# Attention value product: third product on 128 weight columns, and high and low parts transposed by separate transfers

**Trace summary.** One profiled execution on the slowest core, in us unless ns is written; L12 is line 12 of the kernel. 1 busy time (PEld: TensorE's weight loads), 2 busy tenths in 40 slices (PEclk: granted clock), 3 DMA queues, 4 the chain that ended last, 5 costly groups with the idle time before them and its releaser, 6 DMA issues. The chain is left out here.

```text
span 1263.5 us, 19636 instructions
## 1 busy us (share of the span) xinstructions
PE 1149.0 (91%) x5700; PEld 661.0 (52%) x5700; DVE 929.2 (74%) x1705; ACT 718.1 (57%) x969; POOL 336.7 (27%) x403
## 2 busy tenths in 40 slices
PE   3849999999999999999999999999999975999991
PEld 2724555555555455555555554555555463777760
DVE  6468768776877777687768777776877348888885
ACT  2445757666675766667666757666676331444440
POOL 3140114011411321150114113211500141247761
PEclk8969999999999999999999999999999856999996
DMA  9977978886897789788968978897889579213336
GB/s 150 183 157 133 184 143 155 175 162 133 166 188 151 151 157 182 143 157 168 170 136 166 185 151 154 154 183 142 158 153 163 104 185 329 88 55 101 102 88 220
DMA packets 574779, 196.58 MB, mean 156 GB/s; under 512 B 543184, under 2 KB 566416, under 8 KB 574480
## 3 DMA queue, kind: packets, MB, share of 16 engines
q1 hardware_dynamic: 565776, 171.94, 67.3%
q0 software_dynamic: 8960, 24.13, 9.3%
HBM read 51.32 MB, written 14.68 MB: 52 GB/s over the span
## 5 line engine op out<-in xcount | busy, mean ns | idle before, releaser
L661 DVE CUSTOM_DVE_ANT_0 pr<-slot,mask 128x1024 f32<-128x1024 f32 x256 | 312.3, 1221 | 180.6 <-PE slot L496 160.3
L673 DVE SCALAR_TENSOR_TENSOR parts<-pr,parts 128x1024 f16<-128x1024 f32 x256 | 307.4, 1242 | 7.9 <-ACT parts L577 7.7
L515 PE MATMUL po<-turned,v 128*64 128x256 f16 x1024 | 305.7, 299 | 0.0
L566 ACT ACTIVATE pr<-pr,nbias 128x2048 f32<-128x2048 f32 x128 | 256.4, 2003 | 79.7 <-DVE nbias L666 71.2
L514 PE MATMUL po<-turned,v 128*128 128x256 f16 x1024 | 283.8, 277 | 17.7 <-DMA turned<-parts 17.7
L516 PE MATMUL po<-turned,v 128*128 128x256 f16 x1024 | 291.3, 285 | 0.0
L577 ACT ACTIVATE parts<-pr 128x1024 f16<-128x1024 f32 x256 | 256.7, 1047 | 22.1 <-DMA turned<-parts 17.0
L402 POOL TENSOR_TENSOR xacc<-xacc,y 128x512 f32<-128x512 f32 x64 | 82.9, 1295 | 582.5 <-ACT y L589 582.5
L495 PE MATMUL slot<-kh,q 128*128 128x512 f32 x512 | 220.4, 431 | 9.6 <-PE slot L441 4.7
L515 PEld LDWEIGHTS po<-turned,v 128*64 128x64 bf16 x1024 | 109.0, 106 | 196.3 <-issue 167.6
L496 PE MATMUL slot<-kl,q 128*128 128x512 f32 x512 | 205.3, 401 | 0.0
(11 more groups left out here) (168 smaller groups left out, 1272.0 us busy)
## 6 DMA issues: line engine op xcount, KB each, us to landing
w<-in_L_ffn_expert_w_dram SPq DMA_DIRECT2D x16, 384.0 KB, 10.1
mask<-in_adj_dram POOLq DMA_DIRECT2D x4, 1024.0 KB, 28.5
v_all<-turned SPq DMA_DIRECT2D x4, 1024.0 KB, 10.4
turned<-parts SPq DMA_TRANSPOSE x256, 4.5
raw_v<-v_all SPq DMA_DIRECT2D x7, 512.0 KB, 3.8
kh<-kh POOLq DMA_DIRECT2D x14, 256.0 KB, 2.8
kl<-kl POOLq DMA_DIRECT2D x14, 256.0 KB, 2.8
w<-in_L_ffn_expert_w_dram SPq DMA_DIRECT2D x16, 192.0 KB, 10.5
```

What stands on the lines that cost most here:

```text
L515: pe.matmul(o[0:DK, :], v[:, kt, 2 * DK:3 * DK], high, start=False, stop=False)
L566: act.activation(pr[:, i, :], pr[:, i, :], ACT.Exp, bias=nbias[:, i:i + 1], scale=EXP_SCALE, accum_out=rsum[:, m % 2, j:j + 1]).then_inc(s ...
L661: dve.tensor_tensor_reduce(pr[:, i, cols], slots[k % NS][:, :], mask[:, qt, cols], 1.0, -3.0e38, ALU.add, ALU.max, mx[:, i, half:half + 1] ...
L673: dve.scalar_tensor_tensor(parts[:, u % 4, 1, :], pr[:, (2 * m + j) % 4, cols], LIFT, parts[:, u % 4, 0, :], ALU.mult, ALU.subtract).then_ ...
```

**Timings so far.**

| | before |
|---|---|
| median of 3 runs | 1265.24 us |
| the profiled execution, its time | 1265.26 us |
| its span in the profile | 1263.5 us |
| granted TensorE clock, mean | 0.948 |
| busy: TensorE, VectorE, ScalarE, GpSimd | 1149.0, 929.2, 718.1, 336.7 us |
| value products (lines 514, 515, 516), 1024 of each, mean of one | 277, 299, 285 ns |
| transposing transfers | 256, median 4.5 us from issue to landing |

**Computes.**

```python
keys = jnp.einsum('nj,hjk->hnk', node_matrix, Wks)
queries = jnp.einsum('nj,hjk->hnk', node_matrix, Wqs)
values = jnp.einsum('nj,hjk->hnk', node_matrix, Wvs)
atts = jnp.einsum('hqk,hmk->hqm', queries, keys) / key_dim ** 0.5
atts = atts - 1e+16 * (1.0 - adj)[None, :, :]
atts = jax.nn.softmax(atts, axis=-1)
return jnp.einsum('hqm,hmk,hko->qo', atts, values, Wo)
```

**Modification.** The values' layout becomes, for each two key tiles, seven blocks of 64 columns: first, second and third part of the even tile, a block of zeros, then third, first and second part of the odd tile. So each third part has a block of zeros beside it, and the third product takes 128 weight columns (third and zeros, or zeros and third) and writes all 128 output partitions. For odd tiles the order is zeros, third, so that tile's third part is added to the second half of the output. The zeros are written once. The transfer of a half tile becomes two of 128 x 1024, one for the high part, issued once that is written, and one for the low part; the waits on transposed halves count 32 in place of 16.

```diff
--- before.py
+++ after.py
@@ -62,7 +62,7 @@
         kh = sb("kh", [P, N], F32R)
         kl = sb("kl", [P, N], F32R)
         q = sb("q", [P, N], F32R)
-        v = sb("v", [P, NT, 3 * DK], BF16)
+        v = sb("v", [P, NT // 2, 7, DK], BF16)
         pr = sb("pr", [P, 4, N])
         parts_at = nc.sbuf_base
         parts = sb("parts", [P, 4, 2, SLOT_W], F16)
@@ -73,7 +73,7 @@
         wh = sb("wh", [P, J, 2, DK], F32R)
         wl = sb("wl", [P, J, 2, DK], F32R)
         raw_v = sb("raw_v", [P, NT, DK])
-        rest_v = sb("rest_v", [P, QT, DK])
+        rest_v = sb("rest_v", [P, QT // 2, 2, DK])
         raw_o = sb("raw_o", [P, D])
         woh = sb("woh", [P, D], F32R)
         wol = sb("wol", [P, D], F32R)
@@ -131,6 +131,7 @@
         s_turned = [[[sem(f"s_turned{a}{j}{half}") for half in range(2)] for j in range(2)] for a in range(2)]
         s_pv_half = sem("s_pv_half")
         s_pv = sem("s_pv")
+        s_zero_v = sem("s_zero_v")
         s_oh = sem("s_oh")
         s_ol = sem("s_ol")
         s_rinv = sem("s_rinv")
@@ -212,7 +213,7 @@
             return sum(FIRST <= k[0] < FIRST + BODY for k in d)
 
         PER = dict(copies=32, half_tile=4 * BODY, tile=2 * BODY, pair=BODY, slot=per(SLOT), buf=per(SLOT) // NS, hi=per(HI),
-                   two_hi=2 * per(HI), turn=16 * BODY // 2, v=16, head=1, raw=16, head2=2, wo=32)
+                   two_hi=2 * per(HI), turn=32 * BODY // 2, v=16, head=1, raw=16, head2=2, wo=32)
         assert PER["slot"] % NS == 0 and BODY % 4 == 0
 
         def attention(eng, step, keys):
@@ -280,13 +281,14 @@
             def turn(p, j, half, off):
 
                 u = 4 * p + 2 * j + half
-                sp.wait_ge(s_low, u + 1 + off["half_tile"])
-                if p >= 2:
+                for part, made in enumerate((s_high, s_low)):
+                    sp.wait_ge(made, u + 1 + off["half_tile"])
                     sp.sem_inc(s_sync_tick)
-                    sp.wait_ge((s_pv_half, s_pv)[half], p - 1 + off["pair"])
-                sp.sem_inc(s_sync_tick)
-                out_ = turned[:, p % 2, half, :, :, j * P:(j + 1) * P].rearrange("p c k n -> p (c k) n")
-                sp.dma_start_transpose(out_, parts[:, u % 4, :, :].rearrange("p c n -> p (c n)")).then_inc(s_turned[p % 2][j][half], 16)
+                    if p >= 2 and part == 0:
+                        sp.wait_ge((s_pv_half, s_pv)[half], p - 1 + off["pair"])
+                        sp.sem_inc(s_sync_tick)
+                    out_ = turned[:, p % 2, half, part, :, j * P:(j + 1) * P]
+                    sp.dma_start_transpose(out_, parts[:, u % 4, part, :]).then_inc(s_turned[p % 2][j][half], 16)
 
             def step(n, off):
                 c, h = n % PAIRS, n // PAIRS
@@ -344,17 +346,18 @@
             def split_v(part, raw, before):
 
 
-                ts = slice(part * QT, (part + 1) * QT)
-                first, second, third = (v[:, ts, i * DK:(i + 1) * DK] for i in range(3))
+                ts = slice(part * QT // 2, (part + 1) * QT // 2)
+                first, second, third = v[:, ts, 0:6:5, :], v[:, ts, 1:7:5, :], v[:, ts, 2:5:2, :]
+                raw = raw.rearrange("p (t s) k -> p t s k", s=2)
                 pool.tensor_copy(first, raw).then_inc(s_v, 1)
                 pool.wait_ge(s_v, before + 1)
-                pool.tensor_tensor(rest_v[:, :, :], raw, first, ALU.subtract).then_inc(s_v, 1)
+                pool.tensor_tensor(rest_v[:, :, :, :], raw, first, ALU.subtract).then_inc(s_v, 1)
                 pool.wait_ge(s_v, before + 2)
                 pool.sem_inc(s_pool_tick)
-                pool.tensor_copy(second, rest_v[:, :, :]).then_inc(s_v, 1)
+                pool.tensor_copy(second, rest_v[:, :, :, :]).then_inc(s_v, 1)
                 pool.wait_ge(s_v, before + 3)
                 pool.sem_inc(s_pool_tick)
-                pool.tensor_tensor(third, rest_v[:, :, :], second, ALU.subtract).then_inc(s_v, 1)
+                pool.tensor_tensor(third, rest_v[:, :, :, :], second, ALU.subtract).then_inc(s_v, 1)
 
             zero = dict.fromkeys(PER, 0)
             split_qk(0, zero)
@@ -364,6 +367,7 @@
             pool.tensor_copy(wvh[:, :], wv_raw).then_inc(s_wv, 1)
             pool.wait_ge(s_wv, 1)
             pool.tensor_tensor(wvl[:, :], wv_raw, f32(wvh[:, :]), ALU.subtract).then_inc(s_wv, 1)
+            pool.memset(v[:, :, 3, :], 0.0).then_inc(s_zero_v, 1)
             for t in range(TC, NT):
                 diagonal(t)
             split_wo(0, zero)
@@ -502,6 +506,7 @@
                         if kt == 0:
                             if m == 0:
                                 pe.wait_ge(s_vcopied, NT)
+                                pe.wait_ge(s_zero_v, 1)
                             if m >= 2:
                                 pe.wait_ge(s_ol, m - 1 + off["pair"])
                         if kt % QT == 0 and m % PAIRS == 0:
@@ -509,11 +514,14 @@
                             pe.wait_ge(s_v, 16 * (m // PAIRS) + 4 * (kt // QT + 1) + off["v"])
                         if kt % HK == 0:
                             for jt in range(2):
-                                pe.wait_ge(s_turned[m % 2][jt][half], 16 * (m // 2 + 1) + off["turn"])
+                                pe.wait_ge(s_turned[m % 2][jt][half], 32 * (m // 2 + 1) + off["turn"])
                         high, low = (turned[:, m % 2, half, c, kt % HK, :] for c in range(2))
-                        pe.matmul(o, v[:, kt, 0:2 * DK], high, start=(kt == 0), stop=False)
-                        pe.matmul(o[0:DK, :], v[:, kt, 2 * DK:3 * DK], high, start=False, stop=False)
-                        last = pe.matmul(o, v[:, kt, 0:2 * DK], low, start=False, stop=(kt == NT - 1))
+                        pair_at, third_at = ((0, 2), (5, 3))[kt % 2]
+                        two = v[:, kt // 2, pair_at:pair_at + 2, :].rearrange("p s k -> p (s k)")
+                        third = v[:, kt // 2, third_at:third_at + 2, :].rearrange("p s k -> p (s k)")
+                        pe.matmul(o, two, high, start=(kt == 0), stop=False)
+                        pe.matmul(o, third, high, start=False, stop=False)
+                        last = pe.matmul(o, two, low, start=False, stop=(kt == NT - 1))
                         if kt == HK - 1:
                             last.then_inc(s_pv_half, 1)
                         elif kt == NT - 1:
@@ -570,7 +578,7 @@
                         u = 4 * m + 2 * j + half
                         cols = slice(half * SLOT_W, (half + 1) * SLOT_W)
                         if m >= 1:
-                            act.wait_ge(s_turned[(m - 1) % 2][j][half], 16 * ((m - 1) // 2 + 1) + off["turn"])
+                            act.wait_ge(s_turned[(m - 1) % 2][j][half], 32 * ((m - 1) // 2 + 1) + off["turn"])
                         if m == 0 and j == 0 and half == 0:
                             act.wait_ge(s_vall, NT)
                         act.wait_ge(s_prob, 2 * m + j + 1 + off["tile"])
```

**Predicted.** The tensor engine was taken to bound the 64 pairs at 13.2 us each, then transfers at 11.1 to 11.5 us; 64 times 1.7 to 2.1 us, 110 to 135 us, comes off, giving 1,145 us, range 1,092 to 1,215 us.

**Outcome.** The edit saved 7.1% of the run time.

The changed kernel takes 1174.21 us in the median of 4 runs (1172.76 to 1176.11), the kernel before beside it 1265.79 us: the ratio is 0.9287, with a 95% interval of 0.9255 to 0.9319. That is 91.6 us less, where 120 were predicted; the time lies inside the predicted range.

A forecast was written before the change was run, and what follows sets the result against it.

The forecast's parts named there:

- TensorE set the pace before: In the 64 query-tile pairs, the tensor engine is busy 822 of 842 us; 128 columns everywhere save about 195 us.
- The length of the stretch: The 64 pairs of query tiles run from 88 to 930 us, about 13.2 us each.
- Transfers as the next limit: In the pairs, transfers that can't be packed closer hold a pair at 11.1 to 11.5 us; 110 to 135 us come off.
- Halves take near half: On the transfer queue, part of the 2.1 us median issue is waiting, so half-size transfers take near half.
- The slower outcome of which I warned: On the transfer queue, cost per transfer makes eight issues take 16.8 us a pair, about 1,495 us total; slower: chance 0.08.
- The earlier start of the high part wasn't needed: In the transposing transfers, starting the high part earlier hides latency but isn't needed while there are four buffers.
- GpSimd's part: Zeroing and the values' new layout lie on GpSimd, which is busy for only 186 of 842 us.

**Why the gain came, and why it was 92 us and not 120.**

**The main cause.** A value product with 64 weight columns between two with 128 cost TensorE 0.22 us per key tile, and with 128 columns in all three products that cost is gone: starts that were 0.20, 0.23 and 0.12 us apart are all 0.11 us apart. With the wider third product alone, and the transfers left as they were, the kernel took 1155.8 us in place of 1264.8 us, 109 us less. Splitting the transfers then takes 18 us back, which gives the 1174.2 us of the change as made. Of the 28 us missing from the 120 forecast, these 18 are one part; the other 11 are missing with the wide product alone.

The weight loads (PEld) show where the 0.22 us lay. In the kernel before, near the product starts of 503.35 (L515), 503.58 (L516) and 503.69 us (L514):

```profile
503.34 0.11 PEld L515 LDWEIGHTS po<-turned,v 128*64 128x64 bf16 x1 [0.21 <-issue]
503.57 0.10 PEld L516 LDWEIGHTS po<-turned,v 128*128 128x128 bf16 x1
503.59 0.10 PEld L514 LDWEIGHTS po<-turned,v 128*128 128x128 bf16 x1
```

In the changed kernel, for the product that starts at 514.41 us (L523):

```profile
514.30 0.10 PEld L523 LDWEIGHTS po<-turned,v 128*128 128x128 bf16 x1
```

Between two products of 128 columns the load starts 0.10 to 0.11 us ahead of its product, beside the product before it. The load of the 64-column product, and that of the product behind it, start only 0.01 us ahead, so both loads lie in the open; 106 and 96 ns in the mean, they make up, as an estimate, 0.20 of the 0.22 us. The Trainium skill, "TensorEngine Tiling (Array Packing)", Key Properties, says that changing the tiling mode drains TensorE; the spacings of 0.20 and 0.23 us before and after each 64-column product, beside 0.11 us elsewhere, agree with it. The load of 64 columns was no shorter, either: 106 ns in the mean, beside 98 ns for 128. The Trainium skill, "TensorE: Matmul & The Clock Gate", on the weight-path modes, has the fast weight load on only with 128 weights of a type other than FP32, and the trace agrees. No run here changes the load's speed alone, so what share of the cost it has stays open.

**TensorE set the pace before: right.** It was busy for 98% of the 64 pairs. A key tile was to become 0.19 us shorter; by the spacing of the starts it became 0.22 us shorter, 225 us over 1,024 key tiles. TensorE's busy time in the pairs fell by 194 us (899.7 to 706.0), at a granted clock of 0.94 in place of 0.98, a loss that the forecast had put at nothing; with the high part alone transposed and the clock at 0.98 it fell by 214 us (to 685.5). The 194 us are 2.1 times what the kernel gained, and the rest was to be lost to other limits, as forecast.

**The length of the stretch: wrong.** The prediction took the 64 pairs to end at 930 us and to last 13.2 us each. They end at 1009 us: the last transposing transfer starts at 993.9 us and the products of the last key tile at 1008.7 us. Most pairs do take 13.3 us, but at each change of head the pair in which the next head's keys are projected takes 19.4 us and the one behind it 15.5 to 17.0 us, so the mean is 14.4 us (starts of the pairs' first value products). So the limits put on a mean pair were too low: the DMA engines have 0.83 x 14.4 = 12.0 us of packets in it, not 11.1, and TensorE keeps 706 us of work over 64 pairs, 11.0 us, not 10.1.

**Transfers as the next limit: right in kind.** The forecast was a pair of 11.1 to 11.5 us, 1.7 to 2.1 us less than before. With the wide product and one transfer per half tile the mean pair went from 14.4 to 12.7 us, 1.7 us less, with the DMA engines at 0.96, the nearest to full that any kernel came. Both lengths had been taken too short by about as much, and the error drops out of their difference; that the sum came out as near as it did is in part luck. The change's pairs take 13.0 us, with the DMA engines at 0.93. Leaving out the low part's transfers, half of the bytes and half of the issues, brought the kernel to 1124.2 us, so they cost the changed kernel 50 us. Halving the bytes alone, at the same count, took it to 1142.2 us: 32 us are the bytes'. With half the bytes and half the issues left out, and the issue only once the low part is written (1121.0 us), VectorE is busy for 92% of the pairs' time and the DMA engines for 52%.

**"Halves take near half" to issue: this step failed, and the 18 us are its likely price.** Half of the median of 2.11 us would be 1.05; the halves took 1.25, so that a half tile's issues take 2.5 us in place of 2.1. The least that the queue is occupied is 1.32 us by a transfer of 128 x 2048, 1.23 us by half of that, 1.19 us by a quarter, and 1.10 us by 4 KB: nearly all of it is a price per transfer. The median of 2.1 us for the large ones held waiting, which I read rightly, but I also halved the part that does not depend on the size. With eight issues a pair the queue waited for the engines in 8% of the time; with four in 21%. The DMA engines themselves had no more to do with the split: the packets of these transfers' queue took 72.6% of a span of 1172.9 us, and 74.1% of 1153.5 us without it, 852 and 855 us. The same price shows at half the bytes: 256 transfers took 1121.0 us, 512 transfers of half the size 1142.2 us, though the 256 were issued only when the low part was written. The slower outcome of which I warned, eight issues of 2.1 us, did not come about, since the smaller ones stay near their least (1.25 us beside 1.23); but with one 4 KB transfer per half tile added to the wide product's kernel, where the large one still took 1.8 us and the small one 1.5, the queue ran without a pause and the kernel took 1346.4 us, more than before any change. That run was to come to 1170 to 1185 us if an added issue cost 1.2 us, so it shows the limit but not the 18 us.

**The earlier start of the high part wasn't needed: right.** The split lets the high part's transfer start before the low part is written. Transfers land in 3.3 us in place of 4.5, and with the 64-column product left in, the split alone gained 4.6 us (ratio 0.997). With 128 columns it loses 18 us. With the high part alone transposed, a start delayed until the low part is written cost nothing (1121.0 us beside 1124.2).

**GpSimd's part: right in direction, with a side effect overlooked.** TensorE's weight loads waited for the new layout of the values for 0.8 us in all. But the instructions of VectorE and GpSimd became slower with work and shapes unchanged: VectorE's writing of the low part went from 1242 to 1330 ns in the mean, GpSimd's addition from 1295 to 1752 ns. VectorE's work in the 64 pairs rose from 680 to 694 us, 10.8 us each; the 9.9 us forecast had left out the pairs past 930 us too. That the two meet more often in shorter pairs is my reading; the last section shows one such meeting.

**What to carry to other kernels.**

A product with fewer weight columns between full ones cost more here than it saved; padding its weights with zeros to the full width takes the switch away, if the output rows can take the added zeros. Before a transposing transfer is split, add up the issues on its queue: here each occupies it for at least 1.1 to 1.3 us, from 4 KB to 512 KB, so a split doubles the count and hardly lowers the least cost of one, and it showed only when the engine that set the pace had been made faster. To forecast what is left after the busiest engine is relieved, take the mean over all rounds of the loop, the rare long ones included, and test two changes made together one by one: the better kernel here was half of the change.

**What was not expected of the hardware.**

- Issuing a transposing transfer took 1098, 1188, 1231 and 1317 ns at the least for 4, 128, 256 and 512 KB (sizes from the shapes; float16), so 128 times the bytes added 0.22 us. Among large transfers the median is longer: 2.1 us in the median with 512 KB transfers only, 1.5 us for a 4 KB transfer between 512 KB ones.
- The DMA engines' share can hide a queue's limit: the kernel with eight transfers of 128 KB a pair had them at 0.49, while its queue waited for the engines in 8% of the time, and it was 21 us slower than one with four of 256 KB, at 0.52.
- VectorE's writing of the low part and GpSimd's work hold each other up. In the changed kernel's timeline, two low parts take 2.35 us where GpSimd starts no more than a copy beside them, and 2.83 us beside its subtraction and the copy after it (start us, duration us):

```profile
502.63 2.35 DVE L681 SCALAR_TENSOR_TENSOR parts<-pr,parts 128x1024 f16<-128x1024 f32 x2
504.16 1.08 POOL L352 CAST v<-raw_v 128x256 bf16<-128x256 f32 x1 [6.60 <-PE po L524]
505.32 0.67 POOL L354 TENSOR_TENSOR rest_v<-raw_v,v 128x256 f32<-128x256 f32 x1
...
507.84 2.83 DVE L681 SCALAR_TENSOR_TENSOR parts<-pr,parts 128x1024 f16<-128x1024 f32 x2
508.05 1.54 POOL L354 TENSOR_TENSOR rest_v<-raw_v,v 128x256 f32<-128x256 f32 x1
509.76 1.17 POOL L357 CAST v<-rest_v 128x256 bf16<-128x256 f32 x1 [0.17 <-POOL rest_v L354]
```

  The same GpSimd subtraction took 0.67 us at 505.32 us, beside VectorE's reading of PSUM. Of the two low parts from 507.84 us on, the first took 1.22 us, as long as one undisturbed, although the subtraction had started beside it; the second started at 509.0 us and took 1.70 us, and ended 1.1 us after the subtraction. So the one that had started first lost nothing, and the one that started later was held up. The Trainium skill, "GPSIMD Engine Reference", Specifications, says that GpSimd shares its SBUF interfaces with VectorE, with contention when VectorE reads two SBUF inputs, as this instruction does; the trace agrees, with 0.48 us added on VectorE's side, all in the second low part, and 0.87 on GpSimd's.
